# Graph and attention kernel on one core: causal mask fused into VectorE's maximum, a third chunk added on GpSimd, mixing of two heads a pass later, new slots

### What does this kernel compute?

```python
# x: (16, 512, 128) f32, adj: (16, 512, 512) i32
x = x + gnn(_layernorm(x), adj)     # h = x W_msg; sum over neighbours, divided by degree; + x W_upd + bias; relu
x = x + ffn(_layernorm(x))

# ffn: NH = 4 heads, NE = 4 experts a head, D = 32
sx = jnp.einsum('bsh,ndh->bnsd', x, hl_w) + hl_b[None, :, None, :]
q = jnp.einsum('bnsd,neod->bneso', sx, wq)
k = jnp.einsum('bnsd,nod->bnso', sx, wk)
v = jnp.einsum('bnsd,nod->bnso', sx, wv)
causal = jnp.where(jnp.tril(jnp.ones((s, s), bool)), 0.0, -jnp.inf)
scores = jnp.einsum('bnesd,bntd->bnest', q, k) * d ** 0.5 + causal
att = jax.nn.softmax(scores, axis=-1)
qkv = jnp.einsum('bnest,bntd->bnesd', att, v)
# zero where sx == 0; gate: softmax over the experts of qkv @ gate_w + gate_b
mixed = jnp.einsum('bnsed,bnse->bnsd', out.reshape(b, nh, s, ne, d), gs)
hn = layernorm(mixed + resid, ln_g, ln_b)
# two dense layers (fc1, relu, fc2), a residual, a layernorm, a softmax gate over the heads
```

### Which lines change?

- In the maxima, tiles with one expert (8 of 11 a head) get no mask product on TensorE. VectorE instead adds a constant row mask (`maskrow`, bf16, the last w columns) to the scores and takes the maximum in one `tensor_tensor_reduce`, which also writes the masked scores to SBUF in bf16. Tiles with two or four experts keep the mask product and the plain reduction.
- For the denominators GpSimd also adds chunk 2 into `psum`, so TensorE reads `psum` and chunk 3 only.
- GpSimd mixes heads 2 and 3 of a pass one pass later; the store of the mixed result moves with them.
- All slot tables are new, and the padding of VectorE's instruction stream has another length and place.

```diff
-FETCH_PAD = 34
+FETCH_PAD, PAD_AT = 108, (1, 15)
-    (2, 3, 1), (2, 2, 1), (3, 0, 1), (0, 0, 4), (2, 0, 1), (3, 3, 1), (1, 0, 2), (3, 1, 1), (1, 2, 2), (2, 1, 1),
-    (3, 2, 1),
+    (2, 1, 1), (2, 2, 1), (1, 2, 2), (1, 0, 2), (3, 3, 1), (2, 3, 1), (3, 2, 1), (0, 0, 4), (2, 0, 1), (3, 1, 1),
+    (3, 0, 1),
-MAX_SLOT = [0, 2, 4, 4, 5, 8, 10, 10, 10, 14, 15]
+MAX_SLOT = [0, 2, 6, 6, 7, 10, 10, 11, 11, 11, 14]
-CHUNK_SLOT = [0, 0, 2, 2, 5, 5, 7, 9, 11, 14, 15]
+CHUNK_SLOT = [1, 1, 3, 3, 6, 7, 7, 8, 10, 14, 14]
-AV_SLOT = [6, 13, 15, 15]
-REST = (2, 3)
-ADD_SLOT, ADD_PARTS = 9, 2
+AV_SLOT = [7, 10, 16, 16]
+REST = (3,)
+ADDS = [(1, 0, 2), (1, 2, 2), (2, 0, 4)]
+ADD_SLOT = [8, 11, 17]
...
-    "rs": (0, 0), "rs2": (1, 2), "mix0": (3, 4), "mix1": (3, 4), "mix2": (3, 7), "mix3": (3, 15), "trs": (0, 5),
-    "g": (0, 13), "fx": (1, 1), "h1m": (2, 4), "trs2": (2, 7), "g2": (3, 1), "fo": (3, 2), "fmul": (3, 14),
+    "rs": (0, 2), "rs2": (1, 7), "mix0": (3, 5), "mix1": (3, 13), "mix2": (0, 5), "mix3": (1, 10), "trs": (0, 10),
+    "g": (1, 0), "fx": (1, 2), "h1m": (1, 14), "trs2": (2, 9), "g2": (3, 4), "fo": (3, 4), "fmul": (3, 9),
+LATE_MIX = (2, 3)
...
+        def add_chunk(pool, ph, v, k, b, n, part):
+            t, e0, ne = ADDS[part]
+            w = S - P * t
+            pool.wait_ge(exp_done, (b * 4 + n) * 11 + LAST_CHUNK[t] + 1)
+            if t == 1:
+                if part == 0 and ph.has("L", k):
+                    bank, c = use_count(ph, v, "L", k)
+                    pool.wait_ge(sh_full[bank], c + 1)
+                sums = PT[:, n % 2, e0 * S:e0 * S + ne * S].rearrange("p (e s) -> p e s", e=ne)[:, :, P:S]
+            else:
+                pool.wait_ge(added, (b * 4 + n) * len(ADDS) + part)
+                sums = psum[:, e0:e0 + ne, P * (t - 1):S - P]
+            a = PT_OFF[t] + e0 * w
+            chunk = PT[:, n % 2, a:a + ne * w].rearrange("p (e s) -> p e s", e=ne)
+            pool.tensor_tensor(psum[:, e0:e0 + ne, P * (t - 1):S - P], sums, chunk, ALU.add).then_inc(added, 1)
...
+                            if n in LATE_MIX and ph.late:
+                                mix_head(pool, v - 2, n)
+                            elif n not in LATE_MIX and ph.prev and not ph.ending:
                                 mix_head(pool, v - 1, n)
...
                     for i in range(ne):
-                        nc.tensor.matmul(MX[:, mx_bank(n, pos), i * w:i * w + w], QT[0:96, n, e0 + i, P * c:P * c + P],
-                                         KT[0:96, n, 0:w], start=(i == 0), stop=False)
-
+                        mm = nc.tensor.matmul(MX[:, mx_bank(n, pos), i * w:i * w + w], QT[0:96, n, e0 + i, P * c:P * c + P],
+                                              KT[0:96, n, 0:w], start=(i == 0), stop=(ne == 1))
+                    if ne == 1:
+                        mm.then_inc(mx_full, 1)
+                        return
                     diag = MX[:, mx_bank(n, pos), 0:ne * w].rearrange("p (e s) -> p e s", e=ne)[:, :, P * c:w]
                     nc.tensor.matmul(diag, identb[:], maskneg[:, 0:ne, :], start=False, stop=True).then_inc(mx_full, 1)
...
                             if i == 1:
-                                pe.wait_ge(added, (b * 4 + n + 1) * ADD_PARTS)
+                                pe.wait_ge(added, (b * 4 + n + 1) * len(ADDS))
...
+                    if ne == 1:
+                        held(dve)
+                        nc.vector.tensor_tensor_reduce(out=masked[:, mx_bank(n, pos), 0:w], in0=MX[:, mx_bank(n, pos), 0:w], in1=maskrow[:, S - w:S],
+                                                       scale=1.0, scalar=BIG, op0=ALU.add, op1=ALU.max,
+                                                       accum_out=mx[:, n % 2, e0, c:c + 1]).then_inc(mx_free, 1)
+                        return
                     tile = MX[:, mx_bank(n, pos), 0:ne * w].rearrange("p (e t) -> p e t", e=ne)
                     nc.vector.tensor_reduce(mx[:, n % 2, e0:e0 + ne, c], tile, AX.X, ALU.max).then_inc(mx_free, 1)
```

More of the change, by code:

```diff
@@ L60 @@
 LAST_CHUNK = [3, 7, 9, 10]
-AV_SLOT = [6, 13, 15, 15]
-REST = (2, 3)
-ADD_SLOT, ADD_PARTS = 9, 2
+AV_SLOT = [7, 10, 16, 16]
+REST = (3,)
+ADDS = [(1, 0, 2), (1, 2, 2), (2, 0, 4)]
+ADD_SLOT = [8, 11, 17]
 USES = [
[7 rows of a table removed]
-    ("fg_b", 3, 12, 0), ("sxn", 3, 13, 0),
[8 rows of a table added]
 ]
 PLACE_AT = (0, 3)
-V_SLOT, OM_SLOT = 3, 0
+V_SLOT, OM_SLOT = 2, 0
 VECTOR_AT = {
[3 rows of a table removed]
-    "head": (3, 9), "head2": (3, 9), "out": (3, 15),
[3 rows of a table added]
+    "head": (3, 10), "head2": (3, 10), "out": (3, 13),
 }
 SCALAR_AT = {
-    "xn": (0, 5), "xn2": (1, 10), "adj": (0, 13), "lex": (3, 0), "sq": (0, 13), "sq2": (2, 5), "fex": (3, 9),
+    "xn": (0, 7), "xn2": (1, 10), "adj": (0, 10), "lex": (3, 6), "sq": (0, 8), "sq2": (2, 9), "fex": (3, 9),
 }
 POOL_AT = {
-    "rs": (0, 0), "rs2": (1, 2), "mix0": (3, 4), "mix1": (3, 4), "mix2": (3, 7), "mix3": (3, 15), "trs": (0, 5),
-    "g": (0, 13), "fx": (1, 1), "h1m": (2, 4), "trs2": (2, 7), "g2": (3, 1), "fo": (3, 2), "fmul": (3, 14),
+    "rs": (0, 2), "rs2": (1, 7), "mix0": (3, 5), "mix1": (3, 13), "mix2": (0, 5), "mix3": (1, 10), "trs": (0, 10),
+    "g": (1, 0), "fx": (1, 2), "h1m": (1, 14), "trs2": (2, 9), "g2": (3, 4), "fo": (3, 4), "fmul": (3, 9),
 }
+LATE_MIX = (2, 3)
 BANK = {(name, k): bank for name, k, _, bank in USES}
@@ L121, in __init__ @@
         self.prev = 1 <= v <= B
+        self.late = 2 <= v <= B
         self.tail = TAIL_LAG <= v < B + TAIL_LAG
@@ L280, in build @@
         masknegT = sb("masknegT", [P, NE, P], BF16)
+        maskrow = sb("maskrow", [P, S], BF16)
+        masked = sb("masked", [P, MX_BANKS, S], BF16)
         blocks = sb("blocks", [P, NH])
@@ L498, in body @@
                         sp.dma_start(nz_dram, nzT[:]).then_inc(nz_out, 16)
-                    if k == 3 and ph.prev:
-                        ready(x_pool.sem, x_pool.after(v - 1, "mixed3"))
-                        keep(mixring, v - 1, mixed[:].rearrange("p c n d -> p (c n d)"), mix_kept)
+                    for b in ([v - 2] if k == 1 and ph.late else []) + ([v - 1] if k == 3 and ph.ending and ph.prev else []):
+                        ready(x_pool.sem, x_pool.after(b, "mixed3"))
+                        keep(mixring, b, mixed[:].rearrange("p c n d -> p (c n d)"), mix_kept)
                     if k == 3:
@@ L602, in _ @@
             pool.memset(masknegT[:], 0.0)
+            pool.memset(maskrow[:], 0.0)
             pool.memset(blocks[:], 1.0)
@@ L618, in _ @@
                                    pattern=[[-1, P]], channel_multiplier=1)
+            pool.affine_select(out=maskrow[:], in_=maskrow[:], compare_op=ALU.is_ge, fill=BIG, base=S - P,
+                               pattern=[[-1, S]], channel_multiplier=1)
             pool.affine_select(out=masknegT[:], in_=masknegT[:], compare_op=ALU.is_ge, fill=BIG, base=0,
@@ L644, in body @@
                         at = (k, s)
-                        if s == ADD_SLOT and ph.block(k, 2):
-                            add_chunk(pool, ph, v, k, *head(v, k, 2))
+                        for part, slot in enumerate(ADD_SLOT):
+                            if slot % SLOTS == s and ph.block(k, 2 + slot // SLOTS):
+                                add_chunk(pool, ph, v, k, *head(v, k, 2 + slot // SLOTS), part)
                         if ph.prep and at == POOL_AT["rs"]:
@@ L653, in body @@
                         for n in range(NH):
-                            if ph.prev and at == POOL_AT[f"mix{n}"] and not ph.ending:
+                            if at != POOL_AT[f"mix{n}"]:
+                                continue
+                            if n in LATE_MIX and ph.late:
+                                mix_head(pool, v - 2, n)
+                            elif n not in LATE_MIX and ph.prev and not ph.ending:
                                 mix_head(pool, v - 1, n)
@@ L1023, in _ @@
             nc.vector.memset(KT[96:98], -MSCALE).then_inc(k_rows, 1)
-            for _ in range(FETCH_PAD):
-                held(dve)
             def place():
@@ L1185, in mix @@
                         step("lw2", nc.vector.tensor_tensor(lw2[:], lw[:], r, ALU.mult))
+                        if ph.ending:
+                            dve.wait_ge(x_pool.sem, x_pool.after(b - 1, "mixed3"))
                         for n in range(NH if ph.ending else 0):
@@ L1295, in body @@
                             place()
+                        if ph is PHASES[0] and at == PAD_AT:
+                            for _ in range(FETCH_PAD):
+                                held(dve)
                         if ph.prev:
```

### What does the profiler show before the change?

One profiled execution on the slowest core, in us unless ns is written; L12 is line 12 of the kernel. 1 busy time (PEld: TensorE's weight loads), 2 busy tenths in 40 slices (PEclk: granted clock), 3 DMA queues, 4 the chain that ended last, 5 costly groups with the idle time before them and its releaser, 6 DMA issues.

```text
span 1208.1 us, 33303 instructions
## 1 busy us (share of the span) xinstructions
PE 1091.7 (90%) x10836; PEld 664.5 (55%) x10928; DVE 878.3 (73%) x2013; ACT 660.3 (55%) x1458; POOL 615.9 (51%) x545
## 2 busy tenths in 40 slices
PE   3689999999999999999999999999999999998632
PEld 3346656565656556565656556565656556554312
DVE  3366666777877878777877878777877878776565
ACT  2236565565656665665665665565666665555310
POOL 2012251557555556657465656657465556656412
PEclk9689999999999999999999999999999999999855
DMA  3243434242342423241342424342243422320000
GB/s 109 79 121 77 118 82 116 80 109 62 90 119 77 116 75 108 82 119 52 83 121 82 116 69 112 84 114 58 80 120 86 112 73 70 87 78 19 1 18 17
DMA packets 81898, 102.43 MB, mean 85 GB/s; under 512 B 11700, under 2 KB 61364, under 8 KB 81844
## 3 DMA queue, kind: packets, MB, share of 16 engines
q1 hardware_dynamic: 81844, 101.72, 30.4%
HBM read 63.41 MB, written 23.07 MB: 72 GB/s over the span
## 4 chain that ended last, share of the span: by engine, by line
PE 57%; DVE 9%; issue 7%; ACT 5%; POOL 4%; DVEq 1%; POOLq 0%; ACTq 0%
PE O L729 9%; PE ST L714 8%; PE MX L699 8%; PE SH L784 7%; PE SH L765 4%; PE SH L812 4%; PE SH L757 3%; PE MX L703 3%; PE SH L736 2%; PE ST L717 2%; ACT PT L909 2%; PE SH L855 1%; PE SH L850 1%; DVE mx L1064 1%; PE SH L866 1%
## 5 line engine op out<-in xcount | busy, mean ns | idle before, releaser
L1064 DVE TENSOR_REDUCE mx<-MX 128x1 f32<-128x384 f32 (+3 forms) x704 | 422.7, 635 | 89.3 <-PE MX L703 75.6
L909 ACT ACTIVATE PT<-ST 128x512 f32<-128x512 f32 (+1 forms) x704 | 371.5, 560 | 116.5 <-PE ST L717 113.0
L568 POOL TENSOR_TENSOR psum<-PT 128x768 f32<-128x768 f32 x128 | 233.3, 1845 | 60.4 <-ACT PT L909 49.4
L699 PE MATMUL MX<-KT,QT 96*128 96x128 f16 (+3 forms) x1024 | 239.9, 302 | 12.6 <-DVE mx L1064 7.5
L714 PE MATMUL ST<-QT,KT 98*128 98x512 f16 (+1 forms) x704 | 239.2, 365 | 8.7 <-ACT PT L909 5.2
L632 POOL TENSOR_TENSOR trs<-tvs,mhalf 128x16 f32<-128x16 f32 x30 | 87.7, 2924 | 270.1 <-DVE tvs L1208 270.1
L729 PE MATMUL O<-PT,V 128*32 128x512 f32 (+3 forms) x2048 | 182.8, 445 | 3.4 <-ACT PT L909 3.1
L703 PE MATMUL MX<-maskneg,identb 128*128 128x128 bf16 (+2 forms) x676 | 162.0, 240 | 0.0
L717 PE MATMUL ST<-masknegT,identb 128*128 128x128 bf16 (+1 forms) x640 | 148.1, 231 | 0.0
L714 PEld LDWEIGHTS ST<-QT,KT 98*128 98x128 f16 x704 | 69.3, 98 | 132.7 <-ACT PT L909 57.9
L699 PEld LDWEIGHTS MX<-KT,QT 96*128 96x128 f16 x1024 | 89.0, 98 | 81.0 <-DVE mx L1064 21.5
(11 more groups left out here) (180 smaller groups left out, 1638.8 us busy)
## 6 DMA issues: line engine op xcount, KB each, us to landing
QT<-q_scratch SPq DMA_DIRECT2D x128, 256.0 KB, 4.0
adj_i<-adj SPq DMA_DIRECT2D x16, 1024.0 KB, 7.6
q_scratch<-qhi SPq DMA_DIRECT2D x64, 128.0 KB
q_scratch<-qlo SPq DMA_DIRECT2D x64, 128.0 KB
mrep<-nonzero_scratch SPq DMA_DIRECT2D x64, 128.0 KB
xin<-x SPq DMA_DIRECT2D x16, 256.0 KB, 4.3
x2ring<-x SPq DMA_DIRECT2D x16, 256.0 KB, 4.3
KT<-khi SPq DMA_DIRECT2D x128, 32.0 KB, 3.2
```

Of the source, the lines that this page charges most:

```text
L568: pool.tensor_tensor(psum[:, e0:e0 + ne], first, second, ALU.add).then_inc(added, 1)
L699: nc.tensor.matmul(MX[:, mx_bank(n, pos), i * w:i * w + w], QT[0:96, n, e0 + i, P * c:P * c + P], KT[0:96, n, 0:w], start=(i == 0), stop=F ...
L909: nc.scalar.activation(PT[:, n % 2, a:a + ne * w], ST[:, (11 * n + c) % 2, 0:ne * w], ACT.Exp, scale=SCALE).then_inc(exp_done, 1)
L1064: nc.vector.tensor_reduce(mx[:, n % 2, e0:e0 + ne, c], tile, AX.X, ALU.max).then_inc(mx_free, 1)
```

### How fast was the old version?

| what | value |
|---|---|
| median of three runs | 1210.18 us |
| the profiled execution, its time | 1209.97 us |
| its span | 1208.1 us |
| PE (TensorE) busy | 1091.7 us, 90% |
| PEld (weight loads, overlap PE) busy | 664.5 us, 55% |
| DVE (VectorE) busy | 878.3 us, 73% |
| ACT (ScalarE) busy | 660.3 us, 55% |
| POOL (GpSimd) busy | 615.9 us, 51% |
| granted TensorE clock, mean | 0.958 of full |
| chain of waits, share on PE | 57% of the span |

### What happened to the run time?

The edit cost 0.99% of the run time.

The changed kernel takes 1220.34 us (median of four runs, 1218.93 to 1221.85) against 1208.98 us for the kernel before beside it: the ratio is 1.0099, 95% interval 1.0076 to 1.0121. It is 1% slower, where 6% faster was forecast.

The account below looks back on a forecast made before the run. TensorE, busy 68.16 of 70 us, was taken to bound the steady passes. Removed work of 70 to 105 us, a fifth to a quarter taken back, gave 1210 less about 75, 1135 us; 8 in 10 between 1105 and 1175.

Parts of the forecast that it names:

- a fifth to a quarter: Steady passes and ends: share of the 70 to 105 us gain taken back for TensorE's longer waits on VectorE's queue.
- the price of the removed TensorE work: TensorE, steady passes: masks about 0.5 us a head, chunk 2's products 0.6; together 1.1 to 1.65, 70 to 105 us.
- The distances between starts: TensorE: 0.06 us from a mask's start to the next product's start, though one mask lasts 0.22 us.
- GpSimd's add would not become a limit: GpSimd, third add: about 2.45 us over 1024 columns, some 12.3 us a head in all, below 80% busy.
- the ends: Ends of the kernel, outside the steady passes: gain little, covered by the fifth to a quarter taken back.
- the later mixing off the path: GpSimd's mixing of heads 2 and 3 one pass later: lies off the path, no time counted.
- VectorE's fused operation costs what the reduction cost: VectorE, maxima: 680 ns against 686 over 512 columns; VectorE stays near 13.6 us a head, 85% of 16 us.
- the strongest rival: VectorE: fused operation costs 0.4 us more, 16.8 us a head, 17.6 with waits, about 1230 us; slower given 0.10.

### Why was the prediction wrong?

The prediction said that TensorE bounds the steady passes because it is busy 68.16 of 70 us, priced the removed TensorE work at 1.1 to 1.65 us a head (70 to 105 us in all), took the moved work to cost a fifth to a quarter of that because VectorE would be 85% and GpSimd under 80% busy, and came to 1135 us. Measured were 1220.3 us. (A fifth to a quarter off 70 to 105 us leaves 53 to 84, so its 75 us lay in the upper half; and a head took 17.04 us, not 17.25. Both are small beside the miss of 85 us.)

**The main cause, in numbers.** Built up step by step, the change splits into three parts. (A steady pass and the drain are read from the starts of Om, VectorE's product with a head's attention output, once a head; head 60 is the first of the last pass.)

| step | time | difference | one steady pass | drain, from head 60's Om to the end |
|---|---|---|---|---|
| kernel before | 1209 us | | 68.17 us | 113.9 us |
| new slots, later mixing, padding only | 1224.1 us | +15 | 68.56 us | 114.6 us |
| and the fused mask and maximum | 1206.4 us | -17.7 | 67.31 us | 113.3 us |
| and chunk 2 moved from TensorE to GpSimd's third add (the changed kernel) | 1220.3 us | +13.9 | 68.21 us | 123.2 us |

The sizes depend on the order of the steps: with chunk 2 moved first (1231.6 us) the move loses 7.5 us and the fused maximum then gains 11.3. The signs stay. The fused maximum is the only part that gains. By the table the new order and the moved chunk together lose 29 us, and that exceeds it. The single move that turns the change from equal (1206.4 against 1209.2 us, ratio 0.9986, 0.9972 to 1.0000) into a loss is that of chunk 2 to GpSimd's third add.

**Step that failed first: the price of the removed TensorE work.** With the masks and the chunk's products deleted from the kernel before, and nothing in their place, the pass fell from 68.17 to 67.44 us only: 0.18 us a head against a forecast of 1.1 or more, 13 us in all against 70 or more. The distances between starts were read rightly (0.06 us for a mask), but they price work only as long as TensorE is what the others wait for. TensorE's 97% busy did not prove this. A matmul's record is longer than its cost (a mask lasts 0.22 us and costs 0.06), so records bridge the gaps: with 12% of its instructions gone (611 in 70 us instead of 695) TensorE was still 66.52 of 70 us busy. The chain of waits shows what came in its place: TensorE's share of it fell from 57% to 23% of the span, and VectorE (23%), issue (16%) and GpSimd (13%) took it over. So with TensorE's work gone, waits through the engines' in-order queues held the pass only 0.7 us below the old one, and no busy share shows that. Which queue sets this length stays open. The granted clock was full in both (1.00). In the new order the same work was worth more, but still far from the forecast: 17.7 us for the masks (VectorE's fused operation in their place), 12.0 us for the products (nothing in their place), where at least 32 and 38 us were forecast.

**Step that failed second: GpSimd's add would not become a limit.** The forecast let it cost little because GpSimd stays below 80% busy. GpSimd is busy 64% of the span with the add, 2357 ns each as estimated (2.45 us). Taking it away with nothing in its place made the kernel 25.9 us faster, so it was on the path. It costs in two ways, parted by a power operation of the same length, 2.44 us, that moves hardly any data:

- In the steady pass mostly by contention. VectorE's multiply `txs` (the scale of the dense tail), both inputs in SBUF, takes 0.68 us alone, 2.87 us beside the add and 0.72 us beside the power. Of the add's 1.71 us a pass 1.35 vanish with the data traffic. This agrees with the Trainium skill, GPSIMD Engine Reference, the table of engine properties at its start: GpSimd's SBUF interfaces are shared with VectorE, with contention for VectorE's instructions that have two SBUF inputs or run in a two-port mode. The fused maximum and the product Om, which read one input from PSUM, took 0.68 and 0.69 us beside the add as well.
- In the drain mostly not by its data traffic. From VectorE's product Om of head 60 to the end the kernel took 113.9 us before, 123.2 us changed, 114.4 us without the add and 120.6 us with the power, so 6.2 of the 8.8 us stay when the traffic is gone. They go with the time that GpSimd is occupied, but the granted clock differs too: in this stretch it was 0.70 without the add and 0.66 with the add or the power. No run parts the two. The longer drain, +9 us where the forecast let the ends "gain little", is the whole of the measured difference in the profiled executions, since the steady passes are equal (68.17 and 68.21 us).

**Step that failed third: the order of the work.** The forecast had no term for the new slots and put the later mixing off the path, at nothing. Slots, later mixing and padding lose 15 us by themselves. Yet the moved work did not run well in the old slots: both moves in the old order, the third add at slot 13, took 1388.7 us; no other slot for it was tried there. Order and work don't separate, and the forecast treated them as if they did. What in the new order loses the 15 us stays open: slots, mixing and padding were not tried one by one.

**What held.** VectorE's fused operation costs what the reduction cost, 684 ns against 686 over 512 columns, and 82 ns for its accumulator; the strongest rival, that it costs 0.4 us more and makes VectorE the bound, did not happen. Its 1230 us came near the measured time by coincidence. With the masks put back on TensorE the changed kernel took 1231.6 us, 11.3 us more, so the fused operation is a gain beside the add too, of 0.022 us a mask (11.3 us over 512) where the starts suggested 0.06; without the add it is 17.7 us, 0.035 us a mask.

### What carries over to other kernels?

A busy share of 97% on TensorE is no proof that it bounds a kernel of in-order queues: delete the work in question with nothing in its place, and see what the pass gives, before paying other engines to take it over. Count a large element-wise operation on GpSimd twice, once for its time in the queue and once for every VectorE operation on SBUF tensors beside it, and look for a place for it beside VectorE operations that read PSUM (moving the add there was not tried here). Look at the drain by itself: here all 9 us of the difference between the profiled executions lay in it.

### What did the runs show of the hardware?

- A VectorE multiply of 128x512 f32 SBUF tensors that started with a 2.35 us GpSimd add took 2.87 us, and so took as long as if it had waited for nearly the whole add instead of sharing with it; beside a GpSimd power of 2.44 us on 13 columns it took 0.72 us.
- `tensor_tensor_reduce` is two instructions in the trace, 684 ns for 512 columns and 82 ns to read the accumulator; the read starts together with the next instruction (both at 639.96 us in one place, 0.48 us after the start of a 0.56 us operation over 384 columns), and so costs the queue little.
